# Graph-convolution layers: bounded scores without maxima, delta turned by a transposed adjacency, rows transposed as float32r

**Trace summary.** The page is one execution under the profiler, slowest core; times in us unless marked ns, Lnnn a source line. Parts: engine busy times, 40 slices in busy tenths (PEclk is TensorE's granted clock), DMA queues, the critical chain, the costliest instruction groups (busy, mean ns, idle before and its releaser), DMA issues. The chain is left out here.

```text
span 3116.4 us, 75437 instructions
## 1 busy us (share of the span) xinstructions
PE 3037.7 (97%) x24768; PEld 2803.5 (90%) x24768; DVE 2411.0 (77%) x8059; ACT 1984.4 (64%) x5779; POOL 1987.7 (64%) x2261
## 2 busy tenths in 40 slices
PE   8999998999999999799999999989999999999998
PEld 8999997788888887688888888879999999999998
DVE  6888887788888887677777777767778777777777
ACT  4444443898988988788888888854444443333333
POOL 5777776334444343577777777757777776666665
PEclk9999999999999999899999999989999999999999
DMA  4222222677777776555555555542222222222222
GB/s 136 94 94 88 86 88 90 227 252 251 251 248 249 253 251 236 195 200 202 206 205 202 207 200 200 202 158 63 69 68 68 69 63 76 88 94 94 93 94 77
DMA packets 303411, 474.29 MB, mean 152 GB/s; under 512 B 24496, under 2 KB 196784, under 8 KB 303024
## 3 DMA queue, kind: packets, MB, share of 16 engines
q1 hardware_dynamic: 303024, 469.47, 44.7%
HBM read 168.17 MB, written 75.50 MB: 78 GB/s over the span
## 5 line engine op out<-in xcount | busy, mean ns | idle before, releaser
L1289 ACT ACTIVATE l_probs<-l_neg_scores,l_neg_max 128x256 f32<-128x256 f32 x1536 | 766.8, 505 | 9.5 <-DVE l_neg_max L1467 5.4
L1467 DVE CUSTOM_DVE_ANT_0 l_neg_scores<-l_s_ps,l_sbias 128x256 f32<-128x256 f32 x1536 | 568.8, 419 | 137.6 <-PE l_s_ps L1668 137.6
L492 POOL TENSOR_TENSOR l_proj_lo<-l_proj,l_proj_hi 128x384 fp32r<-128x384 f32 x384 | 399.7, 1041 | 293.2 <-ACT l_proj_hi L557 293.1
L673 DVE TENSOR_TENSOR l_proj<-l_proj_ps,l_bias 128x384 f32<-128x384 f32 x576 | 319.3, 554 | 209.9 <-PE l_proj_ps L790 206.5
L790 PE MATMUL l_proj_ps<-l_w_hi,l_ht_hi 128*128 128x384 f32 x1728 | 403.5, 341 | 0.0
L790 PE MATMUL l_proj_ps<-l_w_lo,l_ht_hi 128*128 128x384 f32 x1728 | 393.0, 335 | 0.0
L790 PE MATMUL l_proj_ps<-l_w_hi,l_ht_lo 128*128 128x384 f32 x1728 | 392.9, 334 | 0.0
L1680 PEld LDWEIGHTS l_m_ps<-l_ident_r,l_probs_r 128*128 128x128 f32 x3072 | 299.1, 141 | 50.6 <-issue 36.8
L1477 DVE COPY l_probs_t<-l_m_ps 128x512 f32<-128x512 f32 x448 | 301.7, 685 | 55.1 <-PE l_m_ps L1680 50.8
L557 ACT CAST l_proj_hi<-l_proj 128x384 fp32r<-128x384 f32 x384 | 196.3, 511 | 230.9 <-DVE l_proj L673 230.9
L1680 PE MATMUL l_m_ps<-l_ident_r,l_probs_r 128*128 128x128 f32 x3072 | 332.0, 247 | 3.8 <-DMA l_probs_r<-l_probs 3.8
(11 more groups left out here) (149 smaller groups left out, 7526.7 us busy)
## 6 DMA issues: line engine op xcount, KB each, us to landing
l_probs_r<-l_probs SPq DMA_DIRECT2D x768, 256.0 KB, 2.7
graph_adj<-in_adj SPq DMA_DIRECT2D x160, 256.0 KB, 4.4
graph_x<-x SPq DMA_DIRECT2D x96, 384.0 KB, 3.9
x<-graph_out SPq DMA_DIRECT2D x95, 384.0 KB, 3.3
l_res<-x SPq DMA_DIRECT2D x64, 384.0 KB, 4.2
l_h_r<-graph_h SPq DMA_DIRECT2D x62, 384.0 KB, 3.1
graph_x<-in_x SPq DMA_DIRECT2D x32, 384.0 KB, 4.4
l_res<-in_x SPq DMA_DIRECT2D x32, 384.0 KB, 3.8
```

What stands on the lines that cost most here:

```text
L492: pool.tensor_tensor(proj_lo[:, m, t], proj[:, m, t], proj_hi[:, m, t].bitcast(F32), ALU.subtract).then_inc(proj_split, 1)
L673: nc.vector.tensor_tensor(proj[:, m, t], proj_ps[n % 2][:, 0:D], bias[:, b // graphs * mats + ORDER[m]], ALU.add).then_inc(proj_stored, 1)
L1289: nc.scalar.activation(probs[u % 2][:, n, t], neg_scores[u % 2][:, n, t], ACT.Exp, bias=neg_max[b % 2][:, head, t:t + 1], scale=-1.0, accu ...
L1467: nc.vector.tensor_tensor_reduce(neg_scores[u % 2][:, n, t], s_ps[n][:, t], sbias[b % 2][:, t], -scale, LARGE, ALU.add, ALU.min, neg_max[b ...
```

**Starting point.**

| what | value |
|---|---|
| time, median of 3 runs | 3120.89 us (3118.87 to 3122.04) |
| the profiled execution: its time, its span | 3118.07 us, 3116.4 us |
| TensorE busy in the span | 3037.7 us (97%) |
| VectorE, ScalarE, GpSimd busy | 2411.0 us, 1984.4 us, 1987.7 us |
| from 350 to 520 us (layer 0): TensorE, VectorE, ScalarE, GpSimd busy | 170.00, 139.91, 74.82, 126.08 us |
| from 2250 to 2700 us (layer 3): TensorE, VectorE, ScalarE, GpSimd busy | 450.00, 351.64, 193.38, 329.76 us |
| row maximum (L616), its scaling (L618), mean of one | 680 ns, 170 ns |
| adjacency load of 256 KB (160 in all), median from issue to landing | 4.4 us |
| granted TensorE clock, mean of the span | 0.989 |

**Computes.**

```python
h = relu(layernorm(x)); x = x + L0(h, adj)        # graph convolution
h = relu(layernorm(x)); x = x + L1(h, adj)        # masked attention
h = relu(layernorm(x)); x = x + L2(h, adj)        # attention with a bias
h = relu(layernorm(x)); x = x + L3(h, adj)        # two graph convolutions

# one graph convolution
u = h @ h.T / sqrt(384)
delta = softmax(u) * adj
attn = delta / (delta.sum(-1) + 1e-10)
ctx = (attn above the diagonal) @ (h @ Wl + bl) + diag(attn) * (h @ Ws + bs) \
    + (attn below the diagonal) @ (h @ Wr + br)
o = relu(layernorm(ctx) * gamma + beta)
```

**Patch.** The first convolution of each of layers 0 and 3 is marked `bounded` (64 of the 96 steps). There:

- no row maximum is taken, and the exponential has no bias;
- the exponentials, multiplied by a transposed copy of the adjacency that the host lays out, stand in for the turned delta; since u is symmetric, and without a maximum, exp(u) is symmetric as well. TensorE's four transposes of delta go away;
- that transposed adjacency is loaded for each graph, and VectorE multiplies its diagonal squares by the upper and the lower mask.

In all steps but the first of a stage the rows are transposed from `h_r`, declared float32r, with a float32r identity. Where the step normalises its input, a DMA copies `h_sb` to `h_r`; in the others the load from memory goes to `h_r`. SyncE's order of loads, the place of the pre-normalisation statistics on VectorE and that of its power on GpSimd move too.

```diff
+bounded = graphs * sum(layer.bounded for layer in layers)
+def squares(tensor):
+    return tensor[:].rearrange("p t (s n) -> p (t s) n", n=P)
...
+def move_h(b):                                       # SyncE
+    if b >= total or not of(b).norm:
+        return
+    sp.wait_ge(h_ready, 2 * b)
+    sp.wait_ge(ht_ready, 2 * b)
+    sp.dma_start(h_r[:].bitcast(F32), h_sb[:]).then_inc(h_moved, 16)
+def load_adjt(b):
+    if b >= bounded:
+        return
+    wait(sp, dt_stored, 3 * b)
+    sp.dma_start(adjt_sb[:], rows(adj_t, b % graphs)).then_inc(adjt_loaded, 16)
...
 for b in range(total):                               # SyncE
-    if b + 2 < total and of(b + 2).norm:
-        load_front(b + 2)
-    elif b + 2 == total and following < len(handover.sources):
+    if b + 1 < total:
+        load_adj(b + 1)
+    load_adjt(b + 1)
+    if b + 3 < total and of(b + 3).norm:
+        load_front(b + 3)
+    elif b + 3 == total and following < len(handover.sources):
         sp.wait_ge(h_ready, 2 * (total - 1))
         handover.load_rows(sp, following)
-    if b + 1 < total:
-        load_adj(b + 1)
+    move_h(b + 2)
     if b > 0:
         store(b - 1)
         load_res(b + 1)
...
 split_dt(b); split_proj(b, 3)                        # GpSimd
+if b + 2 <= total:
+    pre_power(b + 2)
 if b > 0:
     scale_rows(b - 1)
     shift_rows(b - 1)
-if b + 2 <= total:
-    pre_power(b + 2)
 post_power(b)
...
 def normalise(b):                                    # ScalarE
-    wait(act, ht_ready, 2 * b)
+    if b == 1:
+        act.wait_ge(ht_ready, 2)
+    wait(act, h_moved, 16 * (b - 1))
 def exponentials(b):
-    act.wait_ge(max_steps, 2 * b + 2)
+    if of(b).bounded:
+        act.wait_ge(u_ready, b + 1)
+    else:
+        act.wait_ge(max_steps, 2 * (b - bounded) + 2)
+    wait(act, dt_stored, 3 * b)
     for t in range(RT):
-        nc.scalar.activation(exp_sb[:, t], u_ps[:, t], ACT.Exp, bias=neg_max[:, t:t + 1], scale=scale,
+        nc.scalar.activation(exp_sb[:, t], u_ps[:, t], ACT.Exp,
+                             bias=0.0 if of(b).bounded else neg_max[:, t:t + 1], scale=scale,
...
+def mask_adjt(b):                                    # VectorE
+    if b >= bounded:
+        return
+    dve.wait_ge(adjt_loaded, 16 * b + 16)
+    wait(dve, dt_stored, 3 * b)
+    for to, mask in ((adjt_upper, upper), (adjt_lower, lower)):
+        nc.vector.tensor_tensor(to[:], squares(adjt_sb)[:, 0:4:3], mask[:], ALU.mult).then_inc(adjt_masked, 1)
 def store_dt(b):
+    if of(b).bounded:
+        dve.wait_ge(exp_made, 2 * b + 2)
+        dve.wait_ge(adjt_masked, 2 * b + 2)
+        wait(dve, dt_split, b)
+        exp = squares(exp_sb)
+        nc.vector.tensor_tensor(delta_t[:, 0], exp[:, 0:4:3], adjt_upper[:], ALU.mult).then_inc(dt_stored, 1)
+        nc.vector.tensor_tensor(delta_t[:, 1], exp[:, 0:4:3], adjt_lower[:], ALU.mult).then_inc(dt_stored, 1)
+        nc.vector.tensor_tensor(delta_t[:, 2], exp[:, 1:3], squares(adjt_sb)[:, 1:3],
+                                ALU.mult).then_inc(dt_stored, 1)
+        return
...
 for n in range(3, 3 * RT):                           # VectorE, step b
+    if n == 5 and b + 2 <= total:
+        pre_norm(b + 2)
     store_proj(b, n)
-if b + 2 <= total:
-    pre_norm(b + 2)
+mask_adjt(b + 1)
 invert_sums(b)
 if b + 1 < total:
     split_ht(b + 1)
...
 def transpose_h(b):                                  # TensorE
     for c in range(CT):
         for t in range(RT):
-            done = nc.tensor.transpose(ht_ps[c // 2][:, c % 2, t * P:(t + 1) * P],
-                                       h_sb[:, t, c * P:(c + 1) * P], ident[:])
+            to = ht_ps[c // 2][:, c % 2, t * P:(t + 1) * P]
+            if b == 0:
+                done = nc.tensor.transpose(to, h_sb[:, t, c * P:(c + 1) * P], ident[:])
+            else:
+                done = nc.tensor.transpose(to.bitcast(F32R), h_r[:, t, c * P:(c + 1) * P], ident_r[:])
...
 def transpose_delta(b):
+    if of(b).bounded:
+        return
```

More of the change, by code:

```diff
@@ L48 @@
 UNIT_FOLDS, GRAPH_FOLDS = 3, 5
-Layer = namedtuple("Layer", "index src biases gamma beta residual dst norm")
+Layer = namedtuple("Layer", "index src biases gamma beta residual dst norm bounded")
 def wait(eng, sem, value):
@@ L236, in wait_out_free, with digcn_stage @@
             eng.wait_ge(self.stored[layer], 16 * b)
-def digcn_stage(nc, tag, graphs, layers, adj, weights, handover, following):
+def digcn_stage(nc, tag, graphs, layers, adj, adj_t, weights, handover, following):
     scale = float(D) ** -0.5
@@ L276, in digcn_stage @@
         ident = sb("ident", [P, P])
+        ident_r = sb("ident_r", [P, P], F32R)
+        h_r = sb("h_r", [P, RT, D], F32R)
         upper = sb("upper", [P, RT, P])
@@ L287, in digcn_stage @@
         delta = sb("delta", [P, RT, NODES])
+        adjt_sb = sb("adjt", [P, RT, NODES])
+        adjt_upper = sb("adjt_upper", [P, RT, P])
+        adjt_lower = sb("adjt_lower", [P, RT, P])
         diag_junk = sb("diag_junk", [P, RT, P])
@@ L337, in digcn_stage @@
         adj_loaded = sem("adj_loaded")
+        adjt_loaded = sem("adjt_loaded")
+        adjt_masked = sem("adjt_masked")
         res_loaded = [sem(f"res_loaded{n}") for n in range(2)]
@@ L343, in digcn_stage @@
         h_ready = sem("h_ready")
+        h_moved = sem("h_moved")
         h_loaded = sem("h_loaded")
@@ L386, in load_front @@
                     sp.wait_ge(ht_ready, 2 * b)
-                    sp.dma_start(h_sb[:], rows(of(b).src, b % graphs)).then_inc(h_loaded, 16)
+                    sp.dma_start(h_r[:].bitcast(F32), rows(of(b).src, b % graphs)).then_inc(h_loaded, 16)
+            def move_h(b):
[4 more added lines that the diff above has]
+                sp.dma_start(h_r[:].bitcast(F32), h_sb[:]).then_inc(h_moved, 16)
             def load_adj(b):
@@ L407, in _ @@
                 weights.load(sp, 0)
+            load_adjt(0)
             for k, layer in enumerate(layers):
@@ L418, in _ @@
             load_res(1)
+            load_front(2)
+            move_h(1)
             sp.wait_ge(w_split, mats)
@@ L524, in normalise @@
                 if b == total and following < len(handover.sources):
-                    act.wait_ge(ht_ready, 2 * total)
+                    act.wait_ge(h_moved, 16 * (total - 1))
                     handover.normalise(act, following)
@@ L564, in _ @@
                 handover.normalise(act, 0)
+            act.wait_ge(consts_made, n_consts)
+            nc.scalar.copy(ident_r[:], ident[:]).then_inc(consts_made, 1)
             split_ht(0)
@@ L614, in maxima @@
             def maxima(b):
+                if of(b).bounded:
+                    return
                 dve.wait_ge(u_ready, b + 1)
                 nc.vector.tensor_reduce(row_max[:], u_ps[:], AX, ALU.max).then_inc(max_steps, 1)
-                dve.wait_ge(max_steps, 2 * b + 1)
+                dve.wait_ge(max_steps, 2 * (b - bounded) + 1)
                 nc.vector.tensor_scalar(neg_max[:], row_max[:], -scale, None, ALU.mult).then_inc(max_steps, 1)
@@ L674, in store_proj @@
                                         ALU.add).then_inc(proj_stored, 1)
-            def store_dt(b):
-                dve.wait_ge(dt_ready, b + 1)
+            def mask_adjt(b):
[5 more added lines that the diff above has]
+                    nc.vector.tensor_tensor(to[:], squares(adjt_sb)[:, 0:4:3], mask[:], ALU.mult).then_inc(adjt_masked, 1)
+            def store_dt(b):
+                if of(b).bounded:
[8 more added lines that the diff above has]
+                    return
+                dve.wait_ge(dt_ready, b - bounded + 1)
                 nc.vector.tensor_tensor(delta_t[:, 0], dt_ps[:, 0:2], upper[:], ALU.mult).then_inc(dt_stored, 1)
@@ L721, in _ @@
             maxima(0)
+            mask_adjt(0)
             pre_norm(1)
@@ L758, in transpose_h @@
                     handover.wait_head(pe, layers[0].index)
+                elif b == 1:
+                    pe.wait_ge(consts_made, n_consts + 1)
+                    pe.wait_ge(h_moved, 16)
                 elif of(b).norm:
-                    pe.wait_ge(h_ready, 2 * b)
+                    pe.wait_ge(h_moved, 16 * b)
                 else:
@@ L808, in attend @@
                     pe.wait_ge(proj_split, 4 * b + 3 + t)
-                    for n, (m, of) in enumerate(((0, t), (1, t), (t, 1 - t))):
-                        terms = split_terms((delta_t_hi[:, n, t], proj_hi[:, m, of]),
-                                            (delta_t_lo[:, n, t], proj_lo[:, m, of]))
+                    off = 1 - t if of(b).bounded else t
+                    for n, (at, m, tile) in enumerate(((t, 0, t), (t, 1, t), (off, t, 1 - t))):
+                        terms = split_terms((delta_t_hi[:, n, at], proj_hi[:, m, tile]),
+                                            (delta_t_lo[:, n, at], proj_lo[:, m, tile]))
                         for k, (left, right) in enumerate(terms):
@@ L1821, in program @@
     graphs = ins["x"].shape[0]
-    x, adj = ins["x"], ins["adj"]
```

(8 more changed lines are left out.)

**Estimate beforehand.** The prediction took TensorE to bound the kernel: about 31 us from delta transposes and 14 from float32r row transposes made 45 us won, less 3 us for waits and stage starts, giving 3079 us, range 3062 to 3098.

**Effect.** New time over old: 1.015, so slower.

The changed kernel takes 3165.61 us, median of 4 runs (3163.68 to 3175.29), against 3121.18 us before; the ratio is 1.015, 95% interval 1.0128 to 1.0171. It is slower by 44 us.

What follows compares the result with a forecast made beforehand.

Steps and rivals of the forecast that it cites:

- the chain runs through TensorE alone: Where the change acts, TensorE sets the pace, busy all 170 us from 350 to 520 us; one graph takes 15.77 us.
- the delta turns: TensorE's four transposes of delta, removed in 64 of 96 graphs: 0.44 us each graph (first stage about 0.53), about 31 us.
- The masks replace the maximum: On VectorE, two mask products per bounded graph are added and the 0.85 us maximum goes, so its load hardly changes.
- The maximum was off the loop: VectorE's row maxima were off TensorE's path; without them the exponentials only start earlier.
- Six float32r transposes save 0.15 us: TensorE's row transposes at 0.083 us each against 0.108; over 95 graphs about 14 us.
- The way to slower that was named: Late turned-adjacency load holds masks, split and scores 1.5 us per bounded graph: 96 us lost, 3172 us; chance of slower 0.04.

**Why the prediction was wrong.**

**Main cause.** VectorE instructions of the graph convolutions are held while GpSimd works on SBUF, and some of them lie on a second loop, which the prediction did not see. It runs from attend (TensorE's product with delta) through VectorE to the eviction of the second projection tile, which frees the PSUM bank that TensorE needs for the fourth. On it lie the output's statistics, VectorE's 128x2 product of the output's variance and the inverse row sum of delta, the output itself and the weighing, that is the exponentials times the adjacency. The change moves GpSimd's scale and shift of the output rows later. The 1.85 us shift now covers that 128x2 product, which takes 1.00 us instead of 0.16, and TensorE waits for the eviction 1.0 us a step in layer 0 and about 0.6 in layer 3, where it did not wait before.

The size fits. Before the change that eviction ended 0.05 us (layer 0) and 0.28 us (layer 3) ahead of TensorE's next tile. An estimate from these rows, step before less this slack plus the added 0.84 us, gives 15.95 - 0.05 + 0.84 = 16.74 us in layer 0 and 15.77 - 0.28 + 0.84 = 16.33 us in layer 3; measured were 16.76 and 16.34. (The step of layer 3 that it takes the slack from has a held weighing, as nearly all have after the change.) It leaves out the row transposes, which got 0.18 us shorter, and attend, which got about as much longer (3.36 us instead of 3.15 in layer 3); why attend did was not tried.

Four runs show the cause by taking holds away:

- With the 128x2 product and the one behind it written as two instructions with one tensor input each, and nothing else changed, this stretch of VectorE took 0.37 us less, the step 0.39 us (layer 0) and 0.37 us (layer 3) less, and the kernel 3147.24 us.
- With the turned adjacency loaded and masked for one graph alone (the others reuse it, which leaves out their own) the kernel took 3158.25 us. With GpSimd's power (the inverse square root of a variance) for the rows of a later graph put back behind the shift on top of that, so that the product takes 0.16 us, it took 3113.91 us. So that order of GpSimd is worth 44 us there. In layer 3 it also takes the hold off the weighing (420 ns in the mean instead of 821); in layer 0 it does not, and the step falls by 0.56 us.
- With the exponentials in PSUM the kernel took 3097.08 us with the same number of VectorE instructions, the same order and the same loads. There the weighing is not held any more (0.42 us instead of 1.23 for one of the two of a step), while the 128x2 product still is, 0.79 us in the mean of layer 0. So no single hold explains the time: the sum of the holds on the loop does, and the one that the change added used up more than the slack.

Putting the power back in the full changed kernel does not cure it (3191.64 us): VectorE's second mask product over the turned adjacency then takes 2.05 us, the split (low half) of the next graph's turned rows comes late, and TensorE's scores wait 0.84 us for it. With the bounded path switched off everywhere the kernel took 3126.52 us, the time before within the interval; there the product takes 0.64 us in layer 0. Why it is held longer in the bounded steps stays open.

The Trainium skill has this rule in "SBUF — State Buffer", section "Who interferes with whom": a VectorE instruction with two SBUF inputs contends with a GpSimd instruction that reads SBUF, and whoever comes second waits for the other to end. This case's trace agrees: the product started at 403.60 us, GpSimd's shift ended at 404.58 and the product at 404.60; with one of the two inputs in PSUM the weighing took 0.42 us beside a GpSimd instruction, and 1.23 us with both in SBUF.

**The step that failed first: the chain runs through TensorE alone, and the delta turns (TensorE's four transposes of delta) are worth 31 us.** The chain named TensorE because it was never seen idle, but the second loop of nearly the same length ran beside it. Before the change the eviction of the second tile ended at 404.98 us and TensorE's next tile began at 405.03: in layer 0 the turns filled a wait. In layer 3 the slack was 0.28 us, less than the 0.44 us of the turns. With the holds off the weighing the saving does come in layer 3, 15.77 to 15.20 us, about the 0.44 and 0.15 us that were forecast; in layer 0 at best 0.34 us came (15.61 us, with the exponentials in PSUM).

**The masks replace the maximum, so VectorE's load hardly changes.** The instructions were priced at the durations they have alone, and VectorE became 110 us busier. Held, the first mask took 1.04 us, and the first product of the turned delta 1.11 instead of 0.41 out of PSUM before. The masks lie off the loop in the changed kernel: dropping masks and load for all graphs but one gave 0.1 us a step. The chain read in layer 3 does not pass through the turned delta either, but no run took that hold away alone. The maximum was off the loop, as forecast: VectorE now waits 0.81 us for GpSimd's power where it made the maximum before.

**The move of GpSimd's power** was not priced at all. It put the shift over the product. In the kernel before, this move and that of the pre-normalisation statistics alone cost 0.4% (3136.51 us, the product at 0.55 us in layer 0).

**Six float32r transposes save 0.15 us.** They went from 0.65 to 0.47 us in the chain (in 94 graphs, not 95, since the first graph of either stage keeps float32). In the second convolution of layer 3, where nothing else of weight changed, the step fell by 0.11 us; attend in the chain is a little longer there (3.22 us against 3.15), and why was not tried.

**The way to slower that was named**, a late load of the turned adjacency that holds masks, split and scores, did not happen: the mask starts with no idle time for the load, apart from 2.2 and 3.8 us at the start of the two stages, and the split of the turned rows ends 0.54 us before the scores load their weights. The price of that rival, 3172 us, is near the measured time by chance.

**What to carry to other kernels.**

An engine without idle time is not proof that its work is the limit: before pricing what is taken from it, look at when the buffer that it needs next came free. Here that was 0.05 us before its use in layer 0 and 0.28 us in layer 3, so taking work from TensorE alone could give little more than that. When work is moved onto VectorE, look at where its inputs lie and what GpSimd does at that time: the exponentials in PSUM instead of SBUF turned a loss of 44 us into a gain of 26. A reordering on GpSimd moves such holds from one VectorE instruction to another, so follow each move to the instruction that it lands on.

**What the runs showed that was not expected.**

- A hold is recorded as busy time, not as idle time. With 8059 VectorE instructions in either, VectorE was busy 2520.5 us in the changed kernel and 2389.9 us with the exponentials in PSUM; the view of idle times shows none of it. It is seen as one instruction with two durations: 0.42 and 1.23 us for the two weighings of a step, in the kernel before as well.
- A small instruction is held like a large one: two elements per partition (0.16 us) waited as long as the GpSimd instruction had left to run and took 1.00 us, where the 128x256 mask took 2.05 us behind another.
- A scalar addition over 128x2 with one tensor input, in SBUF, was held too (0.54 us, ending 0.03 us behind GpSimd's shift), in the run with the products rewritten, while two instructions over 128x1 just before it, beside the same shift, took 0.46 us together. The same section of the Trainium skill's "SBUF — State Buffer" says that a scalar operation can go into a mode that takes both ports and then contends; the row over 128x2 agrees. The statistics over 128x384 (0.55 us) were not stretched beside GpSimd in any of the traces; none took over 0.57 us.
